# A two-layer graph network on one core: slot row numbers by DMA broadcast instead of by TensorE, and one-hot positions kept in PSUM

## The edit

The slots' row numbers of a slab, once made, are stored to DRAM as bf16 by one DMA. From there a DMA of SyncE reads the 512 numbers of four bins into all 125 partitions of an SBUF buffer, 1 KB for each partition; there are four such buffers, so loads run up to four chunks ahead. VectorE compares that bf16 buffer in SBUF, where it compared f32 in PSUM. The four matmuls of `spread_row_no` are gone. The PSUM bank that they filled now holds the target positions 0 to 95 that `make_onehot` compares with, in place of an SBUF tile. The hops of a slab are shared out among its half steps in another way, the first half step beginning with its fourth turn, and `picked` shares memory with another buffer.

```diff
-        n = [7, 6, 7, 6, 7, 6, 7, 4]
+        n = [4, 7, 7, 7, 7, 7, 7, 4]
...
         all_of = hops_of(j)
-        turns_of = TURNS - 3 if slab_ends(j) else TURNS
-        return all_of[len(all_of) * turn // turns_of:len(all_of) * (turn + 1) // turns_of]
+        if starts_late(j):
+            turn -= LATE
+        turns_of = TURNS - LATE if slab_ends(j) or starts_late(j) else TURNS
+        return all_of[max(len(all_of) * turn // turns_of, 0):max(len(all_of) * (turn + 1) // turns_of, 0)]
...
+    slot_no = nc.dram_tensor("slot_no", [n_slabs, BINS * SLOT], BF16, kind="Internal").ap()
...
-        iota_w = sb("iota_w", [P, WINDOW])
...
-        picked = sb("picked", [P, SLOTS, GF])
+        picked = shared[:, 6 * GF:8 * GF].rearrange("p (h e) -> p h e", h=SLOTS)
+        row_no = sb("row_no", [ROWS, ROW_BUFS, HOP_BINS * SLOT], BF16)
...
-        row_no_ps = bank(2)
+        iota_ps = bank(2)[:, 0:WINDOW]
...
+            def store_slot_no(k):
+
+                sp.wait_ge(slot_row_made, units * (k + 1))
+                sp.dma_start(slot_no[k, :].rearrange("(b s) -> b s", s=SLOT), slot_row[:, k, :]
+                             ).then_inc(slot_no_stored, 16)
+
+            def load_row_no(n, at):
+
+                k, c = at // hops, at % hops
+                r = (n * n_slabs * hops + at) % ROW_BUFS
+                sp.wait_ge(slot_no_stored, 16 * (k + 1))
+                if at >= ROW_BUFS:
+                    sp.wait_ge(L[n].slot_pick, at - ROW_BUFS + 1)
+                elif n == 1:
+                    sp.wait_ge(L[0].slot_pick, n_slabs * hops)
+                sp.dma_start(row_no[:, r, :], slot_no[k, c * HOP_BINS * SLOT:(c + 1) * HOP_BINS * SLOT]
+                             .rearrange("(a f) -> a f", a=1).to_broadcast([ROWS, HOP_BINS * SLOT])
+                             ).then_inc(row_no_landed[r], 16)
...
                     if at % HOPS == HOPS - 1:
                         store_hop(n, at // HOPS)
+                        ahead = at // HOPS + ROW_BUFS
+                        if ahead < n_slabs * hops and (n == 1 or ahead // hops == at // HOPS // hops):
+                            load_row_no(n, ahead)
...
                 half_step(0, j, store_y_parts)
+                if slab_made(j) is not None:
+                    store_slot_no(slab_made(j))
+                    for at in range(ROW_BUFS):
+                        load_row_no(0, slab_made(j) * hops + at)
...
                 nc.vector.tensor_tensor(
                     onehot[:, h, :, :],
-                    iota_w[:, :].rearrange("p (a n) -> p a n", a=1).to_broadcast([P, GROUP, WINDOW]),
+                    iota_ps.rearrange("p (a n) -> p a n", a=1).to_broadcast([P, GROUP, WINDOW]),
...
                 s, b = L[n], at % SLOTS
-                dve.wait_ge(s.row_no, at + 1)
+                r = (n * n_slabs * hops + at) % ROW_BUFS
+                dve.wait_ge(row_no_landed[r], 16 * ((n * n_slabs * hops + at) // ROW_BUFS + 1))
                 if at >= SLOTS:
                     dve.wait_ge(s.hop, HOPS * (at - SLOTS + 1))
-                nc.vector.tensor_scalar(slot_pick[:, b, :], row_no_ps[0:ROWS, :], part_col[0:ROWS, 0:1], None,
+                nc.vector.tensor_scalar(slot_pick[:, b, :], row_no[:, r, :], part_col[0:ROWS, 0:1], None,
                                         ALU.is_equal).then_inc(s.slot_pick, 1)
...
-            def spread_row_no(n, at):
-
-                s, k, c = L[n], at // hops, at % hops
-                if at >= 1:
-                    pe.wait_ge(s.slot_pick, at)
-                if n == 0:
-                    pe.wait_ge(slot_row_made, units * (k + 1))
-                for i in range(HOP_BINS):
-                    b = c * HOP_BINS + i
-                    last = nc.tensor.matmul(row_no_ps[:, i * SLOT:(i + 1) * SLOT],
-                                            ident_b[0:BINS, b:b + 1].to_broadcast([BINS, P]),
-                                            slot_row[:, k, :], start=True, stop=True)
-                last.then_inc(s.row_no, 1)
...
                     hop(n, at)
-                    if next_chunk(at) is not None:
-                        spread_row_no(n, next_chunk(at))
```

More of the change, by code:

```diff
@@ L33 @@
 STAGES = 4
+ROW_BUFS = 4
+LATE = 3
 PRELUDE = 16
@@ L155, in slab_starts, with starts_late @@
         return all_of[0] // HOPS if all_of and all_of[0] % slab_hops == 0 else None
+    def starts_late(j):
+        return j >= lead and slab_starts(j) is not None
     def next_chunk(at):
@@ L160, in next_chunk, with slab_made @@
         return c if at % HOPS == 0 and c % hops else None
+    def slab_made(j):
+        un, part = prep_unit(j)
+        return un // units if un is not None and part != 0 and un % units == units - 1 else None
     def prep_unit(j):
@@ L365, in edge_sems @@
             s.table_landed = sem(f"l{n}_table_landed")
-            s.row_no = sem(f"l{n}_row_numbers_spread")
             s.slot_pick = sem(f"l{n}_slot_onehots_made")
@@ L384, in gnn_kernel @@
         L = [edge_sems(0), edge_sems(1)]
+        row_no_landed, slot_no_stored = sems("row_numbers_landed", ROW_BUFS), sem("slot_numbers_stored")
         copied = sem("picked_rows_copied")
@@ L390, in general_sems @@
             s = Names()
-            s.idx, s.key = sem(f"g{n}_idx"), sem(f"g{n}_key")
+            s.idx, s.key = ((L[1].list_away, L[1].list_pick), (L[1].hop, L[1].staged))[n]
             s.gathered = L[1].gathered[n]
@@ L599, in layer1 @@
                     load_ea(g)
+                for at in range(ROW_BUFS):
+                    load_row_no(1, at)
                 for j in range(halves):
@@ L934, in _ @@
             nc.vector.tensor_copy(iota_f[:, :], iota_i)
-            nc.vector.tensor_copy(iota_w[:, :], iota_wi)
+            dve.wait_ge(src_copied, 4)
+            nc.vector.tensor_copy(iota_ps, iota_wi)
             nc.vector.tensor_copy(iota_n[:, :], iota_ni)
@@ L1208, in half_step0 @@
                 first, second = un is not None and part != 1, un is not None and part != 0
-                if slab_starts(j) is not None:
+                if slab_starts(j) is not None and not starts_late(j):
                     slot_onehot(0, slab_starts(j))
@@ L1226, in half_step0 @@
                     scale0(N[0], turn[0], turn[2])
+                if starts_late(j):
+                    slot_onehot(0, slab_starts(j))
                 slot_onehots(0, j, 2)
@@ L1307, in half_step1 @@
                 make_onehot(1, g + 1)
+                if starts_late(j):
+                    slot_onehot(1, slab_starts(j))
                 if m < 0:
@@ L1616, in half_step0 @@
                 first, second = un is not None and part != 1, un is not None and part != 0
-                if slab_starts(j) is not None:
-                    spread_row_no(0, slab_starts(j))
                 do_hops(0, j, 0)
@@ L1717, in half_step1 @@
                 turn = node_turn(j // 2)
-                if slab_starts(j) is not None:
-                    spread_row_no(1, slab_starts(j))
                 edge_product(g)
```

## What the kernel has to compute

```python
def layer0(x, src, dst):                                # x: 12500 x 64
    agg = segment_sum(x[src], dst, 12500)
    return relu((x + agg) @ W1 + b1) @ W2 + b2

def layer1(x, src, dst, edge_attr):                     # edge_attr: 212500 x 64
    msg = gelu(concat([x[src], edge_attr]) @ W_msg + b_msg)
    agg = segment_sum(msg, dst, 12500)
    return gelu(((1 + eps) * x + agg) @ W_upd + b_upd)

x = layernorm(x + layer0(x, src, dst))
x = layernorm(x + layer1(x, src, dst, edge_attr))
```

## Where the time went without the edit

| what | value |
|---|---|
| median of 3 runs | 3235.63 us (3226.94 to 3243.22) |
| the profiled execution's own time, its span | 3229.34 us, 3227.5 us |
| TensorE matmul busy | 2340.8 us, 73% |
| TensorE weight load busy | 2096.0 us, 65% |
| VectorE busy | 2151.4 us, 67% |
| ScalarE busy | 1501.1 us, 47% |
| GpSimd busy | 2393.5 us, 74% |
| DMA | 714,678 packets, 402.70 MB, mean 125 GB/s |
| chain that ended last, by engine | POOL 28%, DVE 21%, PE 21%, issue 18%, DMA 6%, ACT 4% |

### Its profile

The page is one execution under the profiler, slowest core; times in us unless marked ns, Lnnn a source line. Parts: engine busy times, 40 slices in busy tenths (PEclk is TensorE's granted clock), DMA queues, the critical chain, the costliest instruction groups (busy, mean ns, idle before and its releaser), DMA issues.

```text
span 3227.5 us, 84116 instructions
## 1 busy us (share of the span) xinstructions
PE 2340.8 (73%) x31810; PEld 2096.0 (65%) x31810; DVE 2151.4 (67%) x4538; ACT 1501.1 (47%) x2925; POOL 2393.5 (74%) x2188
## 2 busy tenths in 40 slices
PE   3266777777777777776525688888888888888876
PEld 2145766666666667665514577777777777778765
DVE  7467888898989898974412456656656556666554
ACT  1023444444444444443202356666556556666544
POOL 5567777777777777777737777777777777777776
PEclk7568888889889998987757789989989989999999
DMA  3224445445444444454232466667666667666653
GB/s 98 92 71 107 124 118 126 118 124 123 120 118 125 124 124 120 122 127 97 57 97 68 122 149 147 151 148 160 147 148 156 143 148 161 149 147 156 157 128 76
DMA packets 714678, 402.70 MB, mean 125 GB/s; under 512 B 573425, under 2 KB 678589, under 8 KB 714030
## 3 DMA queue, kind: packets, MB, share of 16 engines
q1 hardware_dynamic: 644648, 319.56, 39.0%
q0 software_dynamic: 69632, 77.73, 11.9%
HBM read 263.09 MB, written 133.99 MB: 123 GB/s over the span
## 4 chain that ended last, share of the span: by engine, by line
POOL 28%; DVE 21%; PE 21%; issue 18%; DMA 6%; ACT 4%; DVEq 1%; SPq 0%; POOLq 0%; ACTq 0%
POOL rows L651 24%; PE psum L1446 10%; DVE pick L1121 6%; POOL list_rows L666 4%; DVE onehot L961 2%; PE psum L1711 2%; DVE slot_pick L1108 2%; DVE in_list L1080 2%; DMA rows<-in_x,src_idx 2%; PE psum L1491 2%; DMA shared<-in_edge_attr 2%; ACT away L732 1%; DMA rows<-msg_table,src_idx 1%; ACT stage L753 1%; DVE ranks L1040 1%
## 5 line engine op out<-in xcount | busy, mean ns | idle before, releaser
L651 POOL DMA_INDIRECT rows<-in_x,src_idx x896 | 1003.7, 1120 | 336.7 <-issue 263.9
L651 POOL DMA_INDIRECT rows<-msg_table,src_idx x896 | 1004.3, 1121 | 327.1 <-issue 274.2
L753 ACT CAST stage<-psum 128x384 bf16<-128x384 f32 x1200 | 536.4, 477 | 603.5 <-PE psum L1491 601.2
L1491 PE MATMUL psum<-table,slot_pick 125*128 125x192 bf16 x2400 | 416.1, 257 | 336.7 <-ACT stage L753 177.3
L732 ACT ACTIVATE away<-psum,part 128x512 f32<-128x512 f32 x384 | 263.9, 687 | 657.5 <-DVE pick L1121 652.3
L1108 DVE TENSOR_SCALAR slot_pick<-psum,part_col 125x512 bf16<-125x512 f32 x600 | 447.1, 745 | 81.5 <-PE psum L1473 79.5
L1534 PE MATMUL psum<-slots,pick 100*128 100x64 bf16 x9216 | 479.7, 195 | 5.2 <-ACT pick L736 4.2
L1121 DVE TENSOR_TENSOR pick<-psum,part_col 100x1024 bf16<-100x1024 f32 x384 | 470.4, 1225 | 12.9 <-PE psum L1512 0.5
L975 DVE TENSOR_TENSOR acc<-acc,psum 64x48 f32 x832 | 164.7, 198 | 450.0 <-PE psum L1446 430.8
L1491 PEld LDWEIGHTS psum<-table,slot_pick 125*128 125x128 bf16 x2400 | 180.3, 101 | 399.8 <-DVE slot_pick L1108 284.0
L1534 PEld LDWEIGHTS psum<-slots,pick 100*128 100x128 bf16 x9216 | 427.1, 99 | 11.2 <-issue 6.3
(11 more groups left out here) (145 smaller groups left out, 3498.3 us busy)
## 6 DMA issues: line engine op xcount, KB each, us to landing
slot_rows<-stage SPq DMA_DIRECT2D x600, 192.0 KB
slots<-slot_rows SPq DMA_DIRECT2D x192, 600.0 KB
shared<-in_edge_attr SPq DMA_DIRECT2D x207, 256.0 KB
rows<-in_x,src_idx POOLq DMA_INDIRECT x896
rows<-msg_table,src_idx POOLq DMA_INDIRECT x896
x_parts<-table SPq DMA_DIRECT2D x1, 4687.5 KB
table<-msg_parts SPq DMA_DIRECT2D x1, 4687.5 KB
msg_parts<-shared SPq DMA_DIRECT2D x47, 96.0 KB
```

Source lines behind the costliest of these rows:

```text
L651: pool.indirect_dma_start(out=rows[:, h, k * d:(k + 1) * d], out_offset=None, in_=from_table, in_offset=bass.IndirectOffsetOnAxis(ap=src_i ...
L753: nc.scalar.copy(stage[:, b, part * hop_f:(part + 1) * hop_f], hop_ps[n][at % 2]).then_inc(s.staged, 1)
L1491: last = nc.tensor.matmul(hop_ps[n][at % 2][:, i * d3:(i + 1) * d3], slot_pick[:, chunk % SLOTS, c * SLOT:(c + 1) * SLOT], table[:, chunk ...
```

## Timing with the edit

Faster: a run takes 3.6% less time than it did.

The changed kernel takes 3121.60 us (3109.15 to 3127.13, 4 runs) against 3237.20 us before in the same runs: a ratio of 0.9641, with a 95% interval of 0.9600 to 0.9682, or 116 us less.

A forecast was written before the change was run, and what follows sets the result against it. The prediction took GpSimd to bound both layers, its gathers' excess of about 340 us being all there was to win. Half won and transfers added, 3236 - 170 + 15 gave about 3080 us, range 2960 to 3210 us.

The forecast's parts named there:

- GpSimd bounds both layers: In both layers' steady stretches, GpSimd's busy time and 0.30 us issue gaps fill nearly everything, despite its 74% share.
- what its gathers take beyond 0.94 us is what there is to win: Both layers' gathers: an undisturbed one costs 0.94 us plus a 0.30 us gap; only time beyond that can be won.
- the 340 us that I had reckoned: Excess of 0.16 and 0.20 us per instruction over 960 indirect DMAs in each layer, about 340 us in all.
- the `slot_pick` comparison held the gathers: VectorE's comparison holds GpSimd back for part of the excess; a long gather ended 0.14 us after one beside it.
- my sum: The forecast time: 3236 us, less 170 us of excess won, plus 15 us for transfers, about 3080 us.
- a comparison of bf16 from SBUF would be at least twice as short: VectorE's 600 comparisons of 745 ns each at least halve, about 220 us of VectorE time, mostly in layer 0.
- its shortness shortens the holds: The faster VectorE comparison shortens the time for which a comparison can hold a GpSimd gather.
- My case for a slower kernel: Faster comparison holds gathers harder, transfers delay layer 1: 0.05 us on 1,920 gathers, about 3330 us; slower by over 0.5%: 0.11.
- 247 us of matmuls leave TensorE: The change removes 246.7 us of matmuls from the kernel.
- the added transfers cost 15 us: 600 loads of 125 KB, some 75 MB, lengthen some landings and cost SyncE 600 issues; 15 us given.
- Four buffers: Buffers for the added row-number loads, claimed to keep those loads ahead.
- half of the excess comes back, 170 us: Half of the gathers' excess of about 340 us in both layers is taken as won, 170 us.

## Looking back

### Why the prediction came near by a wrong way

The main cause: the target positions lie in PSUM, so the one-hot of target positions no longer reads both its inputs from SBUF and no longer holds back GpSimd's gathers. With that part alone undone the changed kernel took 3373.5 us instead of 3121.6. In a kernel without row-number matmuls and loads, its comparison still reading PSUM, that part alone took the time from 3237.0 to 3079.6 us, 157 us. The gain measured is 116 us. The kernel before with the positions moved and all else kept was not timed. One way through the change, each step a difference between two timed kernels:

| step | time after it | difference |
|---|---|---|
| kernel before | 3237.2 us | |
| row-number matmuls left out | 3237.0 us | 0 |
| target positions in PSUM | 3079.6 us | -157 |
| comparison on bf16 in SBUF (constant), `picked` moved | 3050.7 us | -29 |
| 600 loads of one partition, hops shared out anew | 3065.3 us | +15 |
| loads into all 125 partitions: the changed kernel | 3121.6 us | +56 |

The times come from three timings, in which the kernel before took 3237.2, 3231.1 and 3231.5 us. Reckoned by each kernel's ratio to it, the steps are +3, -157, -25, +13 and +50 us.

- That GpSimd bounds both layers, and that what its gathers take beyond 0.94 us is what there is to win: right. Over the whole run the long ones, of 1.00 us or more, took 336 us beyond 0.945 us each before, near the 340 us that I had reckoned, and 115 us after; gathers and list loads were busy 2391 us before and 2171 us after.
- That the `slot_pick` comparison held the gathers: this step failed. I read it off one gather that ended at 2424.17 us, 0.14 us after a comparison. It also ended 0.81 us after this one-hot of target positions, which the rows that I had read left out:

```profile
2422.41 0.95 DVE L961 TENSOR_TENSOR onehot<-iota_w,dst_loc 128x768 f32<-128x768 f32 x1
```

In layer 1 (1750 to 3000 us), 134 of 137 long gathers ended 0.812 to 0.822 us after such a one-hot, and none so after a comparison from PSUM. The move of the positions to PSUM stood in no term of my sum, and it is what made the gain.
- That a comparison of bf16 from SBUF would be at least twice as short: right, 358 ns for 745. That its shortness shortens the holds: wrong. It began to hold gathers itself, all 64 long ones of that stretch of layer 1. Put into the kernel before without the other parts, it cost 81 us (3312.0 us for 3231.1), as comparison and one-hot then held gathers end to end; once the one-hot held none, it brought 29 us. My case for a slower kernel, a fast comparison that holds gathers harder, named a real mechanism, which the part that I had left out outweighed.
- That 247 us of matmuls leave TensorE: they did, and brought nothing (3237.0 for 3231.5 us). Only 77 us of them show in TensorE's busy time (2340.8 to 2263.6 us), while its mean granted clock between 300 and 1500 us fell from 0.89 to 0.85; and GpSimd still had 46% of the chain that ended last. TensorE's busy share says nothing of its place on the path. What the matmuls left behind was their PSUM bank, which the positions took.
- That the added transfers cost 15 us: mis-sized. The bytes cost 56 us (50 us by ratios); with one partition loaded in place of 125, the share of the DMA engines in layer 1 fell from 0.79 to 0.68, the comparisons' wait for row numbers from 144 to 12 us, and TensorE's wait for the loads of `edge_attr` from 121 to 52 us. Four buffers did not keep the loads ahead, and other loads landed later too.
- That half of the excess comes back, 170 us: near what was measured without the bytes, 3237.2 to 3065.3 us, 172 us, but by luck. The parts that my sum counted, without the move of the positions, make the kernel slower than before, 3373.5 us; a gain that I had not counted made up for it. Nor is all of the excess run time: where the move of the positions brought 157 us, gathers and lists lost 319 us of busy time, and in layer 1 GpSimd's wait for TensorE's picks rose from 33 to 123 us.

The Trainium skill has this under "SBUF — State Buffer", in the section "Who interferes with whom": a VectorE instruction with two SBUF inputs contends with a GpSimd instruction that reads SBUF, one with at most one SBUF input and outside the two-port modes, in which it takes the ports that it shares with GpSimd, does not, and `tensor_scalar` can enter such a mode. The traces here agree on all three: between 1750 and 3000 us the one-hot let go 134 long gathers with both inputs in SBUF and none with one in PSUM, the comparison none from PSUM in f32 and 64 from SBUF in bf16. The same section reports a probe in which `tensor_tensor` did not stall DMAs; the one-hot is a `tensor_tensor` and did hold these gathers, and the measurement decides.

### What to carry to other kernels

Where GpSimd issues indirect DMAs all the time, look at how long they are in the rows of the kernel itself: a mean of 1.12 us where the shortest is 0.94 is a loss to be found, and its cause is found by the distance from each long gather's end to the ends of VectorE's instructions over the whole stretch, not by one neighbour. Where VectorE's instruction with two SBUF inputs holds them, moving one input to PSUM is worth a try if a bank is free: here it brought 157 us. A faster form of an instruction may cost more than it saves, if it holds GpSimd. And a matmul that is taken away in favour of a broadcast through DRAM is paid in bytes: here 0 us were won on TensorE and 56 us lost on the transfers, though the matmuls' PSUM bank became free for the positions.

### What the runs showed of the hardware

- The release is exact: in layer 1 (1750 to 3000 us) a held gather ended 0.810 to 0.822 us after the end of the instruction that held it, for the f32 one-hot of the kernel before (134 gathers) and for the bf16 comparison of the changed kernel (64) alike.
- Behind `pick` the hold starts ahead of the holder's own start in the records. In the changed kernel a gather began at 2006.57 us and would have been over at 2007.51, the comparison that held it began at 2007.48, and the gather took 2.07 us; with the positions back in SBUF one began at 1957.90 us, should have been over at 1958.84, and the first holder began at 1958.92. Each time `pick`, with one input from PSUM, was running, and the holder stood next in VectorE's queue. So a 0.34 us holder can cost a gather more than 1 us. Why it begins so early was not tried. In the kernel before, from 300 us on, 132 gathers had begun less than 0.945 us before a one-hot that followed `pick` at once, and all were held. Of 92 that would have been over up to 0.65 us before the one-hot began, the 23 within 0.1 us of it were held and the other 69 were not.
- What ran before the holder matters. In the changed kernel, from 300 us on, 77 of 78 gathers under way at the start of a comparison were held by it where `pick` had run just before; none was held by it of 124 where the one-hot from PSUM had run just before, and none of 65 where VectorE had been idle. The runs do not show why.
- Two holders end to end cost more than their sum apart. With no loads in either kernel, the comparison on bf16 in SBUF brought 29 us where the one-hot read PSUM (3079.6 to 3050.7 us, without the row-number matmuls) and cost 81 us where the one-hot read SBUF (3231.1 to 3312.0 us, with them). With both holders and the loads the kernel took 3373.5 us.
